# Reordering the last scanned group, three groups' ends, and the logits of a hierarchical attention

### Which function is being tuned?

```python
x = x + 0.5 * _L0_ffn_ref(_layernorm(x), ...)    # small attention + 8 experts, top 2
x = x + _L0_attn_ref(_layernorm(x), ...)         # hierarchical attention, 16 heads of 64, blocks of 16, 5 coarse levels
x = x + 0.5 * _L0_ffn_ref(_layernorm(x), ...)
x = x + 0.5 * _L1_ffn_ref(_layernorm(x), ...)    # binarised MLP, 128 -> 512 -> 128, gelu
x = x + _L1_attn_ref(_layernorm(x), ...)         # recurrence, then layer norm and an MLP
x = x + 0.5 * _L1_ffn_ref(_layernorm(x), ...)    # the binarised MLP again

# in _L0_attn_ref, at each level: q and k are means over pairs of the level below
S = jnp.einsum('bnid,bnjd->bnij', ql, kl)        # within a block, or a block and its left neighbour
A = jnp.exp(S - S.max(-1, keepdims=True))
y, Av = einsum(A, vl), A.sum(-1)                 # out = sum of y over levels / (sum of Av + EPS)

# in _L1_attn_ref: 1024 steps in order, state of 32
def step(state, inp):
    xb_t, xd_t = inp
    state = jnp.tanh(state @ A.T + xb_t)
    return state, state @ C.T + xd_t
```

### What was edited?

In the last scanned group, TensorE's list puts the down products of `later[0]`'s first two chunks ahead of the transposes of xn_r and the other two behind them; VectorE's list splits the statistics and normalisations of the "z" groups, puts the normalisation of "r" ahead of that of `later[1]`, and moves the updates back. At the ends of the bodies whose next group's first expert products come early (three groups), the four up products are split: one, a hold, one, the last down chunk, one, and the fourth behind the transposes of "p" in place of two bare steps. In attention the two blocks of logits that a head of chunk c brings come two heads later, the shifts, exponentials and sums move along by two heads, and an entry's first four X products each wait for their own ring bank to be read by the entry before instead of for all four.

```diff
--- before.py
+++ after.py
@@ -1161,8 +1161,8 @@
                             issued["h", u, 0] = issued["h", u, 1] = scanned[0]
                         spend(470)
 
-                def e_up(g, e):
-                    for c in (2 * e, 2 * e + 1):
+                def e_up(g, e, chunks=(0, 1)):
+                    for c in (2 * e + i for i in chunks):
                         if c == 0:
                             pe.wait_ge(s_x2T, ONE + g + 1)
                         up_product("e", g, c, w1[:, c * 128:(c + 1) * 128], x2T[g % 2])
@@ -1326,9 +1326,11 @@
                         p_up("z", of)
                         p_down("z", of, (0, 1))
                     if post and not later:
-                        e_up(G + 1, 0)
+                        e_up(G + 1, 0, (0,))
+                        hold(900)
+                        e_up(G + 1, 0, (1,))
                         p_down("r", h, (3,))
-                        e_up(G + 1, 1)
+                        e_up(G + 1, 1, (0,))
                     if not post:
                         pause(14, G == 1)
                     if G == 0:
@@ -1341,7 +1343,7 @@
                     for of in later:
                         p_down("z", of, (2, 3))
                     if post and not later:
-                        pause(2)
+                        e_up(G + 1, 1, (1,))
                     if not post:
                         pause(3, G == 1)
                     if pre:
@@ -1354,8 +1356,9 @@
                     p_mix(h)
                     dense[0] = False
                     p_up("z", later[0])
+                    p_down("z", later[0], (0, 1))
                     p_turn("r", h)
-                    p_down("z", later[0], range(FC))
+                    p_down("z", later[0], (2, 3))
                     p_turn("z", later[1])
                     p_up("r", h)
                     p_up("z", later[1])
@@ -1755,18 +1758,20 @@
                 def last_scanned(h, later):
                     n_T("z", later[0])
                     v_mix(h)
-                    normed(later[1])
+                    n_stats("z", later[1], grp(later[1]))
                     n_norm("r", h, mixed)
+                    n_norm("z", later[1], grp(later[1]))
                     n_T("r", h)
+                    n_stats("z", later[2], grp(later[2]))
                     v_resid(h)
+                    n_T("z", later[1])
+                    n_norm("z", later[2], grp(later[2]))
                     update_bin("z", later[0])
-                    n_T("z", later[1])
-                    normed(later[2])
+                    n_T("z", later[2])
                     update_mlp(h)
                     n_stats("z", later[3], grp(later[3]))
-                    n_T("z", later[2])
+                    n_norm("z", later[3], grp(later[3]))
                     update_bin("z", later[1])
-                    n_norm("z", later[3], grp(later[3]))
                     n_T("z", later[3])
                     dve.drain()
                     update_bin("z", later[2])
@@ -2146,9 +2151,9 @@
                             hi_xm(s, c, h)
                             if c == 0 and h in VALUES_AT and VALUES_AT.index(h) % 2 == 0:
                                 values_out(s, VALUES_AT.index(h))
-                            if c > 0 and h == 12:
+                            if c > 0 and h == 14:
                                 exps(s, 2 * c - 2)
-                            if c == 2 and h == 4:
+                            if c == 2 and h == 6:
                                 exps(s, 1)
                     for k in (3, 4, 5):
                         exps(s, k)
@@ -2227,7 +2232,7 @@
 
                     pe.wait_ge(s_xlo, ONE + 48 * s + max(n - RING + 1, 0))
                     if n < RING:
-                        pe.wait_ge(s_ylo, ONE + 32 * s)
+                        pe.wait_ge(s_ylo, ONE + max(32 * s - (RING - 1) + n, 0))
                     for i, (w, lo) in enumerate((("Mhi", 0), ("Mhi", 1), ("Mlo", 0))):
                         last = nc.tensor.matmul(ring[n % RING][:, :], att[w][:, h * D:(h + 1) * D], src(lo),
                                                 start=(i == 0), stop=(i == 2))
@@ -2355,11 +2360,11 @@
                                 project(s - 1, 7, range(HH) if h == 3 else range(HH, HEADS))
                             if c == 0 and h in VALUES_AT:
                                 turn_values(s, VALUES_AT.index(h))
-                            if c > 0:
-
-                                for j in range(2):
-                                    logits_of(s, 32 * (c - 1) + 2 * h + j)
-                    for blk in range(64, 96):
+
+                            for blk in range(32 * (c - 1) + 2 * h - 4, 32 * (c - 1) + 2 * h - 2):
+                                if blk >= 0:
+                                    logits_of(s, blk)
+                    for blk in range(60, 96):
                         logits_of(s, blk)
                     denominators(s, 0)
                     denominators(s, 1)
@@ -2582,13 +2587,13 @@
                                 update(s - 1, 7)
                             if c == 0 and h in VALUES_AT and VALUES_AT.index(h) % 2 == 1:
                                 values_out(s, VALUES_AT.index(h))
-                            if c > 0 and h == 9:
+                            if c > 0 and h == 11:
                                 shift(s, 2 * c - 2)
-                            if c == 2 and h == 1:
+                            if c == 2 and h == 3:
                                 shift(s, 1)
-                            if c == 2 and h == 6:
+                            if c == 2 and h == 8:
                                 add_up(s, 0)
-                            if c == 2 and h == 12:
+                            if c == 2 and h == 14:
                                 add_up(s, 1)
                     shift(s, 3)
                     add_up(s, 2)
```

### What does the profiler show before the change?

How to read it: one execution, slowest core, us unless ns; L and a number is a source line. 1 busy time by engine, 2 the same in 40 slices (tenths; PEclk the granted TensorE clock), 3 DMA queues, 4 the chain that set the end, 5 groups by cost and what they waited for, 6 DMA issues and landing times.

```text
span 1764.1 us, 36261 instructions
## 1 busy us (share of the span) xinstructions
PE 1617.5 (92%) x14072; PEld 1329.8 (75%) x14072; DVE 984.5 (56%) x2984; ACT 825.0 (47%) x2353; POOL 192.0 (11%) x314
## 2 busy tenths in 40 slices
PE   6898899888998987988888999999999999999987
PEld 5676667647857857858777888888888888888986
DVE  4679676578778688687764434444435343224102
ACT  2443454364664664754344445454454535343222
POOL 2221121001100100100311101111111000001000
PEclk9999999988998998998999999999999999997558
DMA  7000000000000000000000000000000000000000
GB/s 197 1 1 1 1 1 1 1 1 2 2 1 2 2 2 2 2 2 2 2 1 1 1 1 1 7 1 7 1 1 1 1 1 1 1 1 13 6 13 6
DMA packets 12075, 13.08 MB, mean 7 GB/s; under 512 B 1712, under 2 KB 10704, under 8 KB 11344
## 3 DMA queue, kind: packets, MB, share of 16 engines
q1 hardware_dynamic: 11904, 10.77, 2.3%
HBM read 8.67 MB, written 2.10 MB: 6 GB/s over the span
## 4 chain that ended last, share of the span: by engine, by line
issue 45%; POOL 3%; POOLq 2%; PE 0%; DVE 0%; ACT 0%; DVEq 0%; ACTq 0%
POOL att_big L757 1%; POOL r_root_p L1004 0%; POOL r_root_a L1004 0%; POOL r_root_r L1004 0%; POOLq L1003 0%; POOL r_root_z L1004 0%; POOLq L748 0%; POOLq L740 0%; PE r_down L1218 0%; POOL r_roots L996 0%; PE r_up L1157 0%; DVE r_xn_z L1651 0%; POOLq L744 0%; POOLq L995 0%; POOLq L746 0%
## 5 line engine op out<-in xcount | busy, mean ns | idle before, releaser
L1059 PEld LDWEIGHTS r_scan<-r_state,r_wideA 128*128 128x128 f32 x1894 | 318.0, 202 | 95.4 <-ACT r_state L1419 17.4
L1419 ACT ACTIVATE r_state<-r_scan 32x4 f32<-32x4 f32 x1024 | 170.8, 167 | 442.6 <-PE r_scan L1059 426.8
L1059 PE MATMUL r_scan<-r_state,r_wideA 128*128 128x4 f32 x1894 | 311.2, 235 | 7.1 <-ACT r_state L1419 6.3
L1183 PE MATMUL r_down<-moe,r_hT 128*128 128x128 f32 x1024 | 189.3, 300 | 0.0
L1628 DVE SCALAR_TENSOR_TENSOR x_all<-r_down,r_weight,x_all 128x128 f32<-128x128 f32 x256 | 72.1, 344 | 179.7 <-PE r_down L1183 178.6
L1157 PE MATMUL r_up<-r_x2T,moe 128*128 128x256 f32 x512 | 156.7, 409 | 3.5 <-ACT r_hT L1491 3.5
L2455 DVE TENSOR_TENSOR att_big<-at_ring,att_big 128x512 f16<-128x512 f32 x192 | 124.1, 686 | 47.3 <-ACT att_big L2074 46.6
L336 PEld LDWEIGHTS f_down<-moe,f_hT 128*128 128x128 f32 x1024 | 125.6, 194 | 31.6 <-issue 25.7
L2074 ACT ACTIVATE att_big<-at_ring 128x512 f16<-128x512 f32 x192 | 111.5, 596 | 66.6 <-PE at_ring L2232 64.5
L1183 PEld LDWEIGHTS r_down<-moe,r_hT 128*128 128x128 f32 x1024 | 141.6, 193 | 1.1
L336 PE MATMUL f_down<-moe,f_hT 128*128 128x128 f32 x1024 | 126.9, 278 | 3.4 <-ACT f_hT L218 3.4
(11 more groups left out here) (352 smaller groups left out, 3153.0 us busy)
## 6 DMA issues: line engine op xcount, KB each, us to landing
x_all<-in_x SPq DMA_DIRECT2D x8, 256.0 KB, 9.0
moe<-in_moe SPq DMA_DIRECT2D x2, 1024.0 KB, 12.0
out<-x_all SPq DMA_DIRECT2D x8, 256.0 KB, 2.3
att_big<-in_att_wq SPq DMA_DIRECT2D x1, 512.0 KB, 4.7
att_big<-in_att_wk SPq DMA_DIRECT2D x1, 512.0 KB, 6.7
att_big<-in_att_wv SPq DMA_DIRECT2D x1, 512.0 KB, 8.6
att_big<-in_att_wo SPq DMA_DIRECT2D x1, 512.0 KB, 10.4
bin<-in_bin SPq DMA_DIRECT2D x2, 256.0 KB, 5.3
```

Source lines behind the costliest of these rows:

```text
L1059: nc.tensor.matmul(at(to, t), weights[:, :], last, start=False, stop=(t == 127), skip_group_check=True).then_inc(s_step, 1)
L1183: ins = nc.tensor.matmul(down[e % 2][:, s * 128:(s + 1) * 128], hT[c % H_RING][:, s * 128:(s + 1) * 128], w2[:, c * 128:(c + 1) * 128], st ...
L1419: nc.scalar.activation(at(state[b][0:STATE, :]), at(scan[b][0:STATE, :]), ACT.Tanh).then_inc(s_tanh, 1)
```

### How long did it take before?

| what | value |
|---|---|
| median of 3 runs (lowest, highest) | 1757.11 us (1749.77, 1769.4) |
| the profiled execution's own time, its span | 1765.89 us, 1764.1 us |
| busy share: TensorE, VectorE, ScalarE, GpSimd | 92%, 56%, 47%, 11% |
| attention, X products from first to last | 352.2 to 785.4 us |
| last scanned group, dense part, then bare steps | about 1600 to 1705 us, then to about 1727 us |
| granted clock from 1611 to 1720 us | 0.50 to 0.52 |
| mean granted clock | 0.93 |

### What did the forecast say?

TensorE was taken to hold the last scanned group's end and be busiest in attention. Savings of 36 (last group), 16 (logits' waits) and 2 (ring) sum to 54 us: 1703 us, between 1683 and 1741 us.

### Faster or slower?

Change in run time: -3.2%.

The changed kernel takes 1700.98 us (median of 3 runs, 1697.56 to 1706.99), the kernel before 1757.11 us (1749.77 to 1769.4): a ratio of 0.9676, with a 95% interval of 0.9579 to 0.9774. The profiled execution took 1697.56 us, its span is 1695.8 us.

What follows compares the result with a forecast made beforehand.

Steps and rivals of the forecast that it cites:

- TensorE's wait of 2.09 us: Last scanned group, ahead of the transposes of xn_r: the granted clock falls to 0.50 behind it; the new order removes it.
- that term: Last scanned group: if the clock stays up, the 94 us from 1611 to 1705 us shrink to about 58, 36 us less.
- The bare scan steps behind the dense part: End of the last scanned group: bound by latency, they stay as they are.
- Attention's waits: Attention: logits wait 12 times for the last head's low part, 18.2 us; two heads between, 2.3 us, take off 16 us.
- the ring: Attention: freeing the ring bank by bank takes away up to 4.0 us of waits; 2 us were taken.
- The groups' ends: Ends of three groups, reordered: they give a microsecond or two, or nothing.
- The other side: Reordered tail: another wait drops the clock, and later logits delay softmax sums beyond the gain: 1766 us; slower had 0.05.
- The four blocks of logits that now end later: Attention: some 2.3 us in each of four entries, which could delay the softmax sums by more than the waits gave.

### Why was the prediction right in its sum, and where its steps missed?

**The main cause.** The changed kernel is 56 us faster at the median (1757.11 to 1700.98), and in the profiled executions 44.7 of 68.3 us come from the last scanned group, most of which runs at half clock before and at full clock after. What dropped the clock was TensorE's wait of 2.09 us ahead of the transposes of xn_r, the normalised input of the MLP of group 6. With nothing reordered and the wait filled with eight unused products the group takes 87.2 instead of 129.8 us; with everything reordered and a wait of 2.32 us put back it takes 127.6 instead of 85.1 us, and the kernel 1744.21 us (12 runs) instead of 1700.98. In medians the group is worth less: with it alone reordered the kernel came down by 33 us (4 runs), with only the wait filled by 28 us (10 runs). The prediction named this wait, said that the clock falls behind it, and that the new order takes it away: that held. The Trainium skill, page "TensorE: Matmul & The Clock Gate", section "HAM oscillation — how this bites in real kernels", tells of a product loop whose waits for data drop the clock in every pass; this trace agrees in kind, with a fall to 0.50 behind 2.09 us.

**The size of that term.** It was put at 36 us, by records per us: 4.0 at half clock against 6.5 in a stretch of the groups before. The group itself runs at 7.3 per us after, and 94 x 4.0 / 7.3 = 51 us, which would have been 43 us less, near the 44.7 us of the profiled executions. The stretch chosen for full clock was another mixture of work at a mean clock of 0.97, not this group's. At the medians 36 us is no underestimate (33 us with this group alone reordered): the profiled execution of before, from which the term was read, was at 1765.89 us, 9 us above the median, and the half clock behind the wait is not equally long in every execution. The bare scan steps behind the dense part stayed, as forecast (18.6 us before, 18.1 after).

**Attention's waits.** The prediction said that two heads of X products, 2.3 us by the durations of their records, would lie ahead of the logits' waits for the last head's low part and cover nearly all of their 18.2 us. They didn't: 11.7 us are left, 8 waits of up to 1.9 us. One step that failed is the time of a head. Matmul records overlap, and their durations don't add up. TensorE's timeline in the first entry after shows a head from its first product to the logits behind it:

```profile
374.72 0.17 PE L2258 MATMUL at_s<-at_keys,att_big 128*128 128x16 f16 x1
374.75 0.81 PE L2237 MATMUL at_ring<-at_keys,att_M 128*128 128x512 f16 x3
375.39 0.17 PE L2256 MATMUL at_s<-at_keys,att_big 128*128 128x16 f16 x1
```

375.39 - 374.75 = 0.64 us, so two heads are 1.3 us. The logits' first wait in this entry fell from 2.23 to 0.93 us, by just that (2.39 to 1.10 us in the others), and the second, of 0.47 to 1.28 us, is gone.

The other step that failed is that two heads lie ahead of every wait. Behind the last head of an entry's last chunk no head follows, and there the logits wait a third time. Before and after, in the first entry, with what VectorE does ahead of it:

```profile
406.26 0.81 PE L2232 MATMUL at_ring<-at_coarse_q,att_M 128*128 128x512 f16 x3
...
406.36 0.68 DVE L2481 TENSOR_REDUCE at_sums<-at_E 128x32 f32<-128x512 f32 x1
406.95 1.88 DVE L2455 TENSOR_TENSOR att_big<-at_ring,att_big 128x512 f16<-128x512 f32 x3
...
408.88 0.18 PE L2251 MATMUL at_s<-at_keys,att_big 128*128 128x16 f16 x1 [1.53 <-DVE att_big L2455]
```

```profile
402.10 0.81 PE L2237 MATMUL at_ring<-at_coarse_q,att_M 128*128 128x512 f16 x3
...
404.33 0.67 DVE L2486 TENSOR_REDUCE at_sums<-at_E 128x32 f32<-128x512 f32 x1
404.92 0.68 DVE L2460 TENSOR_TENSOR att_big<-at_ring,att_big 128x512 f16<-128x512 f32 x1
...
405.65 0.18 PE L2256 MATMUL at_s<-at_keys,att_big 128*128 128x16 f16 x1 [1.86 <-DVE att_big L2460]
```

This wait rose from 1.53 to 1.86 us, in each of the four entries, and makes 7.4 of the 11.7 us that are left. TensorE has four more blocks of logits to do ahead of it, but the last low part now ends 3.5 us behind the start of the last head's X products (402.10 to 405.60 us), not 2.6 us (406.26 to 408.83 us): the sum, moved by two heads, stands right ahead of it on VectorE. That the move of the sum delays it is read from this order, not tested.

**Why attention gave its 18 us all the same.** With attention alone changed its stage took 576.5 us instead of 594.0. The waits account for less: in the whole change, the logits' waits fell by 6.5 us, the ring's of 4.0 us went to nothing (2 were taken), and the X products' waits for low parts rose from 1.9 to 3.6 us, 8.8 us in sum. The rest is time in which TensorE is busy: the same 7252 records filled 520.60 us before and 509.81 us after, 10.8 us less. It goes with the clock: the mean granted clock of the stage rose from 0.93 to 0.95, that is, half-clock time from 88 to 61 us in the profiled executions of before and after, and time at half clock gives at most half of itself back, so up to 13 us here. Before, a fall of 3.4 us began within 2 us of the end of the logits' first wait in each of the four entries; after, there is none in that place. Over all profiled executions, a fall began there in 10 of 12 entries with attention as before (three executions) and in none of 20 with attention changed (five). That the shorter wait is what spares them is argued from this agreement, not tested by itself, and these four falls are only half of the 27 us; why the other falls are shorter stays open. So the 18 us forecast for attention, 16 for the logits' waits and 2 for the ring, came near the measured 17.5 and 19.6 us by luck: the waits gave half of it, and the clock, which was no term there, the other half.

**The groups' ends.** They were given a microsecond or two, or nothing. With the ends put back and the rest of the change kept, the three groups whose ends were split take 287.2 instead of 274.8 us at a mean clock of 0.96 instead of 1.00. In five profiled executions with the old ends they took 279.6 to 290.5 us at 0.95 to 0.99, in three with the new ones 274.8 us each time at 1.00, so the new ends give at least 5 us. The step that missed is the reading of these ends as bare steps alone; the clock also falls there in many executions. Which of their short waits does it (the longest is 0.81 us, behind four up products in a row) stays open.

**The other side.** The way to a slower kernel was another wait in the reordered group that drops the clock. With xn_r done 3.9 us before TensorE comes to it, none came: between the last scan input and the bare steps the clock stayed at 1.00 in the profiled execution. The four blocks of logits that now end later were put at 2.3 us in each entry; their 24 matmuls start 0.025 us apart, 0.6 us in all. They did not show: the logits' phase of an entry became 3 us shorter (39.2 to 36.3 us in the second to the fourth), and the sums behind it took as long as before.

So the total came out close (1703 us forecast, 1701 measured), but that closeness is in part luck: 54 us were forecast, the profiled executions show 68.3 and the medians 56, as the profiled one of before lay 9 us above its median and that of the changed kernel 3 us below. Only the last group's term had the right reason; against the profiled executions it was too small. Attention's had the right size for another reason, and the ends' was too small.

### What carries over to other kernels?

Where the granted clock is at half for a long stretch, look at the wait right ahead of it before looking at the stretch: in one execution 2 us of waiting cost over 40 us here, in another under 4, and with eight unused products in its place the group took 87.2 us, near its best of 85.1. For the speed at the other clock, count records per us in the same stretch of another execution, or take the nearest like it, and add up starts, not durations, for matmuls that overlap. Where runs scatter, look for falls of the clock that come in some and not in others.

### What did the runs show of the hardware?

The same wait of about 2.1 us was followed by half clock for some 3.4 us in one execution (attention alone changed) and for over 100 us in another (before), and a wait of 2.32 us by over 90 us; which it is differs between executions, and nothing here settles what decides it. During the long stretches TensorE's records fill the time: 40.00 of 40.00 us busy at 0.50 in the changed kernel with the wait put back. The Trainium skill, page "TensorE: Matmul & The Clock Gate", section "What's actually happening", says that activity releases the throttle; in the two long falls a TensorE that is busy by its records, with scan steps among its products, did not get its clock back for as long as the group lasted, while in the short one it did. A wait of 0.31 us in the same place (the new order with 8 copies ahead of xn_r) was followed by no fall.
